# A decoder layer with a state-space scan: the decays of two steps move from PSUM to SBUF, residuals are added by TensorE, and the first loads are reordered

## The edit

`da` becomes an SBUF tensor with room for two steps: ScalarE writes step n into place n % 2 and waits for the scan of step n - 2 instead of n - 1. The residuals of the first two norms are no longer added by VectorE; TensorE multiplies them by the identity into the bank of the projection, and the statistics and ScalarE's normalisation read that bank. `r` and two semaphores go; `stats` has a place for each norm. At the start the convolution's taps are loaded first, the bias is added as the last product of the convolution, not the first, ScalarE's first table is loaded ahead, the first tanh and product of group 1's convolution move behind the first scan, and the first half of group 0's spread loads is split in two, so that the first step waits for a part of it. Two small pieces of ScalarE move by one step. Cut to its core:

```diff
-        r = sb("r", [P, 2, NP, D])
-        stats = sb("stats", [P, NP, 6])
+        stats = sb("stats", [P, 3, NP, 6])
-        da = ps[:, DA_BANK:DA_BANK + 2, :]
+        da = sb("da", [P, 2, 2, R])
...
+                if k == -1:
+                    sp.wait_ge(bank_read[bank_of("dt0", k)], read("dt0", k))
+                    sp.dma_start(dt_rows[nxt, 0], dt[:, 0, :]).then_inc(dt_stored[0], 16)
...
+                    spread_channels(dt_rep, dt_rows, 0, 0, dt_begun, slice(0, 2))
+                    sp.wait_ge(u_stored[0], 16)
+                    spread_channels(u_rep, u_rows, 0, 0, u_begun, slice(0, 2))
+                    spread_channels(dt_rep, dt_rows, 0, 0, dt_loaded[0], slice(2, N4))
+                    spread_channels(u_rep, u_rows, 0, 0, u_loaded[0], slice(2, N4))
...
+                def rows_of(bank, src, first=False):
+                    mm(bank, ident[:, :], src.rearrange("p i d -> p (i d)"), start=first, stop=False,
+                       skip_group_check=True)
...
                     if kind == "outp":
                         bank = job(name)
+                        pe.wait_ge(xres_loaded, k * 16)
+                        rows_of(bank, x_res[:, :, :], True)
                         wait_read("y1")
...
-                        rows_times(bank, attT, wT[:, 3, :], CH)
+                        rows_times(bank, attT, wT[:, 3, :], CH, x1[:, par, :, :])
...
                     for c in range(2):
-                        wait(act, scanned, (k * STEPS + n - 1) * 2 + c + 1)
-                        A(batches(da[:, c, :])[:, :, 1:], batches(dt_rep[:, first + c, :])[:, :, 1:], ACT.Exp,
+                        wait(act, scanned, (k * STEPS + n - 2) * 2 + c + 1)
+                        A(batches(da[:, n % 2, c, :])[:, :, 1:], batches(dt_rep[:, first + c, :])[:, :, 1:], ACT.Exp,
                           scale=a_rep[:, first + c, q:q + 1]).then_inc(exp_ready, 1)
...
-                        V.tensor_tensor_scan(st[:, states(k, n), c * R:(c + 1) * R], da[:, c, :],
+                        V.tensor_tensor_scan(st[:, states(k, n), c * R:(c + 1) * R], da[:, n % 2, c, :],
                                              dbu[:, (k * STEPS + n) % NDB, c * R:(c + 1) * R], 0.0, ALU.mult, ALU.add).then_inc(scanned, 1)
...
                 def first_norm():
-                    src = work("outp")
-                    dve.wait_ge(xres_loaded, k * 16)
-                    V.tensor_tensor(r[:, 0, :, :], rows(src), x_res[:, :, :],
-                                    ALU.add).then_inc(bank_read[bank_of("outp", k)], 1)
-                    dve.wait_ge(bank_read[bank_of("outp", k)], read("outp", k))
-                    statistics(0, r[:, 0, :, :])
+                    statistics(0, rows(work("outp")))
```

More of the change, by code:

```diff
@@ L59, in decoder_layer @@
     assert R == 512 and NH2 == 2 and NP == 4 and SSP == 96 and NS == 16 and STEPS == 16 and G % 2 == 0
-    DA_BANK, C_BANK, Y_BANK = 0, 2, 3
+    C_BANK, Y_BANK = 2, 3
     NST = 3
@@ L231, in decoder_layer @@
         u_rows = nc.dram_tensor("u_rows", [2, NH2, P, R], F32, kind="Internal").ap()
-        conv_in, ssp_in, consts_in = sem("conv_in"), sem("ssp_in"), sem("consts_in")
+        taps_in, bias_in, ssp_in, consts_in = sem("taps_in"), sem("bias_in"), sem("ssp_in"), sem("consts_in")
         x_loaded, ctx_loaded, xres_loaded = sem("x_loaded"), sem("ctx_loaded"), sem("xres_loaded")
@@ L241, in decoder_layer @@
         u_loaded = [sem(f"u_half{i}_loaded") for i in range(NH2)]
+        dt_begun, u_begun = sem("dt_begun"), sem("u_begun")
         stored = sem("stored")
@@ L257, in decoder_layer @@
         pr_ready = sem("pr_ready")
-        x1_ready, x2_ready, o_ready = sem("x1_ready"), sem("x2_ready"), sem("o_ready")
+        o_ready = sem("o_ready")
         dve_step = sem("dve_step")
@@ L289, in _ @@
             row = lambda a, p: a.rearrange("(o n) -> o n", o=1).to_broadcast([p, a.shape[0]])
-            for_conv = [(brow[:, 0:CH], row(t["L0_attn_conv_b"], SSP)),
-                        (w_in[:, :], t["L0_attn_W_in"]),
-                        (w_conv[:, :, :], t["L0_attn_conv_w"].rearrange("k o c -> o k c").to_broadcast([P, KC, CH]))]
+            for_taps = [(w_conv[:, :, :], t["L0_attn_conv_w"].rearrange("k o c -> o k c").to_broadcast([P, KC, CH])),
+                        (w_in[:, :], t["L0_attn_W_in"])]
             for_ssp = [(w_x[:, :, :], t["L0_attn_W_x"].rearrange("(c p) n -> p c n", p=P)),
@@ L309, in _ @@
                       (maski[S:2 * S, :], t["mask_1x1xSxS2_ik0"][0, 0])]
-            assert (len(for_conv), len(for_ssp), len(loads)) == (N_CONV, N_SSP, N_CONSTS)
-            sp.dma_start(x_in[:, :, :], x_rows[0]).then_inc(x_loaded, 16)
+            assert (len(for_taps), len(for_ssp), len(loads)) == (N_TAPS, N_SSP, N_CONSTS)
             with nc.allow_non_contiguous_dma(reason="channels of small vectors go to the partitions"):
-                for dst, src in for_conv:
-                    sp.dma_start(dst, src).then_inc(conv_in, 16)
+                for dst, src in for_taps:
+                    sp.dma_start(dst, src).then_inc(taps_in, 16)
+                sp.dma_start(x_in[:, :, :], x_rows[0]).then_inc(x_loaded, 16)
+                sp.dma_start(brow[:, 0:CH], row(t["L0_attn_conv_b"], SSP)).then_inc(bias_in, 16)
                 for dst, src in for_ssp:
@@ L326, in spread_states, with spread_channels @@
                                  ).then_inc(loaded, 16)
-            def spread_channels(dst, rows, group, half, loaded):
-                src = rows[group % 2, half].rearrange("(j c) r -> c j r", c=C32)
+            def spread_channels(dst, rows, group, half, loaded, blocks=slice(0, N4)):
+                src = rows[group % 2, half].rearrange("(j c) r -> c j r", c=C32)[:, blocks, :]
                 for i in range(N4):
-                    sp.dma_start(dst[i * C32:(i + 1) * C32, half * N4:(half + 1) * N4, :], src).then_inc(loaded[half], 16)
+                    sp.dma_start(dst[i * C32:(i + 1) * C32, half * N4 + blocks.start:half * N4 + blocks.stop, :],
+                                 src).then_inc(loaded, 16)
             def load_c(place, group):
@@ L370, in _ @@
                     sp.wait_ge(dt_stored[1], (k + 1) * 16)
-                    spread_channels(dt_rep, dt_rows, k, 1, dt_loaded)
+                    spread_channels(dt_rep, dt_rows, k, 1, dt_loaded[1])
                     sp.wait_ge(u_stored[1], (k + 1) * 16)
-                    spread_channels(u_rep, u_rows, k, 1, u_loaded)
+                    spread_channels(u_rep, u_rows, k, 1, u_loaded[1])
                     if "T" in kk:
@@ L382, in _ @@
                     sp.dma_start(out_rows[k - 3], o[:, :, :]).then_inc(stored, 16)
-                if "A" in kk:
+                if k == -1:
+                    sp.wait_ge(bank_read[bank_of("dt0", k)], read("dt0", k))
+                    sp.dma_start(dt_rows[nxt, 0], dt[:, 0, :]).then_inc(dt_stored[0], 16)
+                    sp.wait_ge(bc_stored, 16)
+                    spread_states(b_rep[:, 0, :], 0, 0, b_loaded[0])
+                    sp.wait_ge(u_ready, 1)
+                    sp.dma_start(u_rows[nxt, 0], u[:, 0, :]).then_inc(u_stored[0], 16)
+                    sp.wait_ge(dt_stored[0], 16)
+                    spread_channels(dt_rep, dt_rows, 0, 0, dt_begun, slice(0, 2))
[3 more added lines that the diff above has]
+                    spread_channels(u_rep, u_rows, 0, 0, u_loaded[0], slice(2, N4))
+                    spread_states(b_rep[:, 1, :], N4, 0, b_loaded[1])
+                    load_c(0, 0)
+                    sp.wait_ge(bank_read[bank_of("dt1", k)], read("dt1", k))
+                    sp.dma_start(dt_rows[nxt, 1], dt[:, 1, :]).then_inc(dt_stored[1], 16)
+                    sp.wait_ge(u_ready, 2)
+                    sp.dma_start(u_rows[nxt, 1], u[:, 1, :]).then_inc(u_stored[1], 16)
+                elif "A" in kk:
                     for c in range(NH2):
@@ L391, in _ @@
                     sp.wait_ge(dt_stored[0], (k + 2) * 16)
-                    spread_channels(dt_rep, dt_rows, k + 1, 0, dt_loaded)
+                    spread_channels(dt_rep, dt_rows, k + 1, 0, dt_loaded[0])
                     wait(sp, dbu_ready, k * STEPS + HALF + 2)
@@ L396, in _ @@
                     sp.wait_ge(u_stored[0], (k + 2) * 16)
-                    spread_channels(u_rep, u_rows, k + 1, 0, u_loaded)
+                    spread_channels(u_rep, u_rows, k + 1, 0, u_loaded[0])
                     sp.wait_ge(u_ready, (k + 1) * NH2 + 2)
@@ L450, in transposes, with rows_times @@
                     last.then_inc(work_ready, 1)
-                def rows_times(bank, lhsT, weights, bias):
+                def rows_times(bank, lhsT, weights, bias, residual=None):
                     mm(bank, ones_b[:, 0:P], brows[:, bias:bias + D].unsqueeze(1).to_broadcast([SSP, NP, D]),
                        start=True, stop=False, skip_group_check=True)
+                    if residual is not None:
+                        rows_of(bank, residual)
```

(96 more changed lines are left out.)

## The program it belongs to

```python
# state-space block: 256 inner channels, 16 states per channel
h  = silu(conv1d(x @ W_in[:, :256]) + conv_b)          # 4 taps, causal
ts, Bmat, C = split(h @ W_x)                            # 64, 16, 16
dt = softplus(ts @ W_dt + b_dt)
dA = exp(dt[..., None] * A)                             # A = -exp(A_log)
dBu = dt[..., None] * Bmat[:, :, None, :] * h[..., None]
state = dA * state + dBu                                # along the 64 rows
y  = (sum over states of state * C + h * D) * silu(gate)
x1 = layernorm(x + y @ W_out)
x2 = layernorm(x1 + cross_attention(x1, ctx, ctx, mask) @ Wo.T + bo)
x3 = layernorm(x2 + tanh(x2 @ W1 @ W2 @ W3 + bias))
```

## Where the time went without the edit

| | |
|---|---|
| median of 3 runs | 1182.09 us (1176.77 to 1182.87) |
| profiled execution: time, span | 1182.75 us, 1181.0 us |
| VectorE (DVE) busy | 1051.7 us, 89% |
| GpSimd (POOL) busy | 1022.6 us, 87% |
| TensorE (PE) busy | 907.8 us, 77% |
| ScalarE (ACT) busy | 737.4 us, 62% |
| mean granted TensorE clock | 0.894 of full speed |

### Its profile

One profiled execution on the slowest core, in us unless ns is written; L12 is line 12 of the kernel. 1 busy time (PEld: TensorE's weight loads), 2 busy tenths in 40 slices (PEclk: granted clock), 3 DMA queues, 4 the chain that ended last, 5 costly groups with the idle time before them and its releaser, 6 DMA issues. The chain is left out here.

```text
span 1181.0 us, 18595 instructions
## 1 busy us (share of the span) xinstructions
PE 907.8 (77%) x6348; PEld 441.6 (37%) x6348; DVE 1051.7 (89%) x1498; ACT 737.4 (62%) x1211; POOL 1022.6 (87%) x584
## 2 busy tenths in 40 slices
PE   5567788887878788788879878787887879776783
PEld 2212233443444243344434343443344434333352
DVE  3588899999999999899998999999998999999962
ACT  2454756657575775757576575757667575756653
POOL 2599898989989999999989899998999899899712
PEclk9768889898989899898989989888998989889897
DMA  3934564644445464543547465344746535364000
GB/s 93 240 80 118 119 148 105 147 106 117 116 102 140 85 178 101 142 109 89 134 86 188 92 150 118 91 117 83 190 91 153 125 90 117 82 167 87 10 19 18
DMA packets 121807, 134.15 MB, mean 114 GB/s; under 512 B 33425, under 2 KB 67698, under 8 KB 121714
## 3 DMA queue, kind: packets, MB, share of 16 engines
q1 hardware_dynamic: 121714, 132.97, 48.1%
HBM read 106.70 MB, written 22.02 MB: 109 GB/s over the span
## 5 line engine op out<-in xcount | busy, mean ns | idle before, releaser
L1014 DVE TENSOR_TENSOR_SCAN st<-ps,dbu 128x512 f32<-128x512 f32 x512 | 594.2, 1205 | 33.7 <-issue 20.7
L1219 POOL TENSOR_TENSOR dbu<-u_rep,b_rep 128x1024 f32<-128x1024 f32 x256 | 600.1, 2364 | 12.7 <-DMA u_rep<-u_rows 12.3
L704 ACT ACTIVATE ps<-dt_rep,a_rep 128x504 f32<-128x504 f32 x512 | 344.5, 683 | 221.1 <-DVE st L1014 218.4
L1229 POOL TENSOR_TENSOR st<-st,c_rep 128x1024 f32<-128x1024 f32 x128 | 302.0, 2359 | 65.9 <-DVE st L1014 65.9
L515 PE MATMUL ps<-st,ysel 128*32 128x512 f32 x1024 | 160.8, 706 | 118.4 <-DVE st L1021 94.8
L1021 DVE TENSOR_TENSOR st<-st,ps 128x1024 f32<-128x1024 f32 x128 | 155.6, 1215 | 2.5 <-PE ps L634 0.5
L537 PE MATMUL ps<-xTp,w_conv 128*128 128x512 f32 x256 | 125.9, 617 | 0.0
L485 PE MATMUL ps<-ident,pr 128*128 128x128 f32 x512 | 81.7, 312 | 52.0 <-ACT pr L724 50.4
L724 ACT ACTIVATE pr<-pr 128x1024 f32<-128x1024 f32 x64 | 67.5, 1055 | 71.3 <-DVE pr L990 70.9
L485 PEld LDWEIGHTS ps<-ident,pr 128*128 128x128 f32 x512 | 66.1, 161 | 99.2 <-issue 98.4
L515 PEld LDWEIGHTS ps<-st,ysel 128*32 128x32 f32 x1024 | 21.3, 112 | 172.7 <-DVE st L1021 107.5
(11 more groups left out here) (122 smaller groups left out, 1133.7 us busy)
## 6 DMA issues: line engine op xcount, KB each, us to landing
dt_rep<-dt_rows SPq DMA_DIRECT2D x128, 256.0 KB, 4.8
u_rep<-u_rows SPq DMA_DIRECT2D x128, 256.0 KB, 7.2
b_rep<-bc_rows SPq DMA_DIRECT2D x256, 64.0 KB, 4.3
dt_rows<-dt SPq DMA_DIRECT2D x32, 256.0 KB, 2.7
u_rows<-u SPq DMA_DIRECT2D x32, 256.0 KB, 5.0
c_rep<-bc_rows SPq DMA_DIRECT2D x128, 64.0 KB, 3.8
x_in<-in_x_dram SPq DMA_DIRECT2D x16, 256.0 KB, 3.0
ctx_in<-in_ctx_dram SPq DMA_DIRECT2D x16, 256.0 KB, 5.9
```

What stands on the lines that cost most here:

```text
L704: A(batches(da[:, c, :])[:, :, 1:], batches(dt_rep[:, first + c, :])[:, :, 1:], ACT.Exp, scale=a_rep[:, first + c, q:q + 1]).then_inc(exp_ ...
L1014: V.tensor_tensor_scan(st[:, states(k, n), c * R:(c + 1) * R], da[:, c, :], dbu[:, (k * STEPS + n) % NDB, c * R:(c + 1) * R], 0.0, ALU.mul ...
L1219: Q.tensor_tensor(dbu[:, (group * STEPS + n) % NDB, :].rearrange("p (c r) -> p c r", c=2), u_rep[:, first:first + 2, :], b_rep[:, q, :].un ...
L1229: Q.tensor_tensor(both, both, c_rep[:, place, :].unsqueeze(1).to_broadcast([P, 2, R]), ALU.mult).then_inc(cs_pool, 1)
```

## Measured

The kernel now needs 37.0% more time.

The changed kernel takes 1618.42 us (median of 4 runs, 1616.95 to 1619.68) against 1182.48 us before (4 runs): a ratio of 1.3701, 95% interval 1.3656 to 1.3746. It is slower by 436 us. Its profiled execution has a span of 1615.5 us.

What follows compares the result with a forecast made beforehand. The prediction took scans and GpSimd taking turns as the bound: 594.2 + 1022.6 us make 1617, with GpSimd's idle ends 1675; less 5 for the head and something for shorter hold-offs, 1660 us, range 1490 to 1750.

Steps and rivals of the forecast that it cites:

- its likeliest case: Mid-kernel, scans with both inputs in SBUF and GpSimd's SBUF reads take turns: 1660 us; slower by over 0.5%: chance 0.85.
- The sum: Whole kernel: scans' 594.2 us plus GpSimd's busy 1022.6 us make 1617 us; with GpSimd's idle time at both ends, 1675 us.
- the head: Start of the kernel: it gets shorter by perhaps 5 us, given back even if the engines take turns.
- The idle time: GpSimd idle in the first 35 and last 41 us, 26.3 + 32.0 us, hides no scans and is added.
- the work done side by side: Scans and GpSimd: if instructions hold each other off for less than their recorded length, some tens of us come back.
- The gain of the other parts, taken as 30 us: Whole kernel without turns: fewer VectorE adds, shorter head and freer scan starts take about 30 us off, to near 1150 us.
- The residual adds: The two adds leave VectorE for TensorE's matrix products, 10.8 + 11.0 = 22 us off VectorE.
- That this gain hides when the engines take turns: With turns, VectorE's freed 22 us hide and shorten nothing; only the head gives back its 5 us.
- That a second place for the decays gives little: Scans may start without ScalarE just having refilled their decays; ScalarE has slack, so little gain, no separate size.
- The other side, about 1150 us, if the scan left GpSimd undisturbed: A scan, 1205 ns for 512 elements, leaves GpSimd undisturbed: about 1150 us; faster by over 0.5%: chance 0.12.

## Afterwards

### Why the prediction was right on the main point and off on some sizes

**The main cause.** The changed kernel lost 436 us because its scans, now with both inputs in SBUF, take turns with GpSimd's instructions that read SBUF: the 512 scans last 1048.8 us in all instead of 594.2. The forecast had this as its likeliest case, and it is what happened. In a small kernel 22 such scans took 24.65 us alone and 11 GpSimd products 25.30 us alone; started together they took 47.74 us. With the decays in PSUM the same pair ran fully side by side (24.63 and 25.32 us). In the layer, moving the decays of one step to SBUF and nothing else took the kernel from 1180 to 1631 us, with the scan's mean from 1205 to 2156 ns; moving them back to PSUM in the changed kernel gave 1137.3 us.

The Trainium skill, page "SBUF — State Buffer", section "Who interferes with whom", says that a VectorE instruction with two SBUF inputs contends with a GpSimd instruction that reads SBUF and not with one that only writes it. The runs agree: beside GpSimd memsets of 951 ns the scans took 24.65 us, the same as alone, and in the layer with every GpSimd operation of the loop made a memset the scan was back at 1205 ns. No run separates the reading from the other differences between a product and a memset.

**The sum.** The forecast added the scans' 594.2 us to GpSimd's busy 1022.6 us, and to that GpSimd's idle time of the first 35 and last 41 us, 58.3 us: 1675 us. It took off 5 us for the head and 10 us for instructions that hold each other off for less than their recorded length, though it spoke of some tens of us for these: 1660. Measured was 1618, with a span of 1615.5 us. Two terms of the sum were too small, and their errors partly cancel.

The idle time was one. In the changed kernel the first scan starts at 36.55 us, and the last ends 59.0 us before the end; GpSimd is idle for 25.5 us ahead of the first and 46.8 us behind the last, and in between are 15 us in which neither a scan nor GpSimd is recorded. That makes 87 us, not 58. The other was the work done side by side: 594.2 + 1022.6 + 87 us is 1704 us, 88 us above the span. If all that scans and GpSimd's instructions gained in length was waiting, 88 us of their work still overlapped (an estimate), where the forecast left 10. In the small kernel each turn of a scan and a product took 3.22 us instead of 3.42. Even if each of the layer's 384 products had such a turn, that would be 77 us (an estimate); which instructions make the 88 us stays open. That 1660 lies only 42 us off is in part luck, and so is that the bare sum of 594.2 and 1022.6, 1617 us, lies next to the measured time.

**The gain of the other parts, taken as 30 us.** It is larger: with the decays back in PSUM the rest of the change took the kernel from 1180.0 to 1137.3 us, 43 us off. The residual adds were sized rightly: VectorE is busy 1029.8 us instead of 1051.7, 21.9 less. The head was forecast at 5 and gave 9.5: the first scan starts at 36.45 us instead of 45.97. The remaining 11 us or so are further idle time of VectorE that went, which the forecast had no term for; its wait for TensorE ahead of the maxima of the attention, for one, fell from 9.6 to 2.0 us.

**That this gain hides when the engines take turns.** Right in kind: with the decays of one step in SBUF in both kernels, the one with the rest of the change takes 1621.1 us and the one without it 1631.2, so of the 43 us about 10 are left (the second is a single execution), about as much as the head alone gave. The adds taken off VectorE had an input in PSUM and were no part of the turns.

**That a second place for the decays gives little.** Right beside the turns; what it gives in a kernel without them was not measured by itself. With one place in SBUF the changed kernel takes 1621.1 us, with two 1618.4, and the intervals of their ratios to the kernel before overlap. ScalarE's waits for the scans fell from 600 to 169 us without moving the end.

**The other side, about 1150 us, if the scan left GpSimd undisturbed.** It did not; but 1137.3 us with PSUM decays shows that this was a fair size for a kernel without the turns.

### What to carry to other kernels

Before an operand of a large VectorE instruction moves from PSUM to SBUF, count its other SBUF inputs and look at what GpSimd does beside it: here a move that left every instruction's work unchanged cost 451 us of 1180. A first size of the price is the sum of both engines' work in place of the longer of the two, read from two rows before anything is built; it leaves out the idle time at both ends and the work that still runs side by side, 87 and 88 us here, which needn't cancel elsewhere. And when a change bundles a gain with such a loss, undo the loss alone: the rest of this one was worth 43 us.

### What the runs showed of the hardware that was not expected

A tiny GpSimd operation can wait for a whole scan, as a large one does. The chain of four operations that ends a norm, 4 elements per partition each, by line and form, first in the changed kernel, then in the one with the decays back in PSUM:

```profile
L1235 POOL TENSOR_TENSOR rstd<-mv,eps 128x4 f32<-128x4 f32 x22 | 18.2, 828 | 29.5 <-DVE mv L1018 29.0
L1237 POOL TENSOR_TENSOR rstd<-rstd,mhalf 128x4 f32<-128x4 f32 x22 | 35.7, 1623 | 1.7
L1240 POOL TENSOR_TENSOR rstd<-rstd,mv 128x4 f32<-128x4 f32 x22 | 4.4, 202 | 1.7
L1243 POOL TENSOR_TENSOR rstd<-zero,rstd 128x4 f32<-128x4 f32 x22 | 19.6, 891 | 1.7
```

```profile
L1235 POOL TENSOR_TENSOR rstd<-mv,eps 128x4 f32<-128x4 f32 x22 | 4.7, 213 | 29.7 <-DVE mv L1018 29.7
L1237 POOL TENSOR_TENSOR rstd<-rstd,mhalf 128x4 f32<-128x4 f32 x22 | 22.4, 1017 | 1.7
L1240 POOL TENSOR_TENSOR rstd<-rstd,mv 128x4 f32<-128x4 f32 x22 | 4.5, 203 | 1.7
L1243 POOL TENSOR_TENSOR rstd<-zero,rstd 128x4 f32<-128x4 f32 x22 | 4.4, 201 | 1.7
```

Three of the four are 0.6 to 0.7 us longer on average, and the third, in this form, is as long as before: 1.9 us more for a chain. ScalarE's wait for the last of them, in the first two norms, was 162.5 us (31 waits) in the changed kernel against 31.1 us with the decays in PSUM; 31 chains of 1.9 us more make about 60 us of that (an estimate), and the rest wasn't separated.

A blocked instruction is recorded as busy, on both engines: VectorE shows 92% of a span of 1615.5 us, though 455 us of its scans' time is more than the same scans took before. The count of instructions in a window and the mean of a group told it; the busy share did not. And TensorE, 64% busy instead of 77%, was granted a mean clock of 0.799 instead of 0.894 of full speed (a mean over stretches at its two levels, 1.2 and 2.4 GHz), and its convolution products took 726 ns instead of 617; TensorE was not what the kernel waited for in the main: VectorE's waits for it add up to 32 us.
